# Attention's output normalisation and projection, merged into attention's last chunk

### Which function is being tuned?

```python
scores = jnp.einsum('bhqd,bhkd->bhqk', q, k) * hd ** (-0.5)
...
attn = jax.nn.softmax(scores + bias[None], axis=-1)
o = jnp.einsum('bhqk,bhkd->bhqd', attn, v).transpose(0, 2, 1, 3).reshape(B, T, D)
return o @ out_w.T + out_b
...
x = x + _mhsa(_ln(x, g_mhsa, b_mhsa), a_ng, a_nb, qkv_w, qkv_b, rel_w, out_w, out_b)
x = x + _conv(_ln(x, g_conv, b_conv), c_ng, c_nb, pw1_w, pw1_b, dw_w, dw_b, bn_g, bn_b, pw2_w, pw2_b)
...
h = _ln(x, c_ng, c_nb)
```

### What was edited?

The block's end between attention and what follows is gone, and with it the explicit load of ScalarE's table there. For seven units of tokens (all of the first six chunks' 2624 queries) VectorE spreads the denominators within 32 rows by a shuffle, takes a reciprocal and multiplies, while the last chunk runs; TensorE projects them after tiles 7, 12, 14 and 18 of that chunk, into banks 5 and 6, and VectorE adds them to `U`. The last chunk's scores go round five banks in place of seven. Its 512 queries follow in two halves of 256 columns, read from bank 7 without a copy, with logarithm and exponential on ScalarE. The steps of the layer norms that need only earlier tokens stand among those steps and ahead of them; the order lists of the three engines say where.

```diff
-            LAST_SLOTS = 7
+            LAST_SLOTS = 5
+            PROJ_BANK, TAIL_BANK = [5, 6, 5, 6], [2, 3]
...
+                    if i == LAST:
+                        for u in PROJECTED_AT.get(j, ()):
+                            pe_project(pe, u)
...
+            OUT_UNITS = [(0, 0), (0, 1), (1, 0), (1, 1), (2, 0), (3, 0), (2, 1)]
+            PROJECTED_AT = {7: (0, 1), 12: (2, 3), 14: (4,), 18: (5, 6)}
+            ADDED_AFTER = {2: ((0, 0, 2),), 4: ((1, 0, 2),), 6: ((2, 0, 1), (3, 0, 1), (2, 1, 2))}
+            DEN_ROW = [HD] * SCORE_ROWS
+            TAIL = AWIDTHS[LAST] // 2
+            ON = hall
+            TDEN, TLOG, TINV = G[:, 0:2 * TAIL], G[:, 2 * TAIL:3 * TAIL], Z2[:, 0:2 * TAIL]
+
+            def unit_tokens(u):
+                c, h = OUT_UNITS[u]
+                first = HALF * h + CH * c
+                return slice(first, min(first + CH, AT0[LAST]))
+
+            def unit_width(u):
+                return unit_tokens(u).stop - unit_tokens(u).start
+
+            def inverse_of(u):
+                half = (G, Z2)[u // NCH]
+                return half[:, CH * (u % NCH):CH * (u % NCH) + unit_width(u)]
+
+            def dve_unit(dve, u):
+                t = unit_tokens(u)
+                copied = next(m for m in range(NAC) if AT0[m + 1] >= t.stop)
+                dve.wait_ge(o_copied, copied + 2)
+                dve.stream_shuffle(inverse_of(u), OS[:, t], DEN_ROW).then_inc(den_ready, 1)
+                dve.wait_ge(den_ready, u + 1)
+                dve.reciprocal(inverse_of(u), inverse_of(u)).then_inc(rden_ready, 1)
+                dve.wait_ge(rden_ready, u + 1)
+                dve.tensor_tensor(ON[:, t], OS[:, t], inverse_of(u), ALU.mult).then_inc(on_ready, 1)
+
+            def pe_project(pe, u):
+                c, h = OUT_UNITS[u]
+                if c >= 2:
+                    pe.wait_ge(u_ready, PROJ_U + c - 1)
+                pe.wait_ge(on_ready, u + 1)
+                pe.matmul(ps[64 * h:64 * h + 64, PROJ_BANK[c], 0:unit_width(u)], wo_sb[:, :], ON[:, unit_tokens(u)],
+                          start=True, stop=True).then_inc(proj_ready, 1)
+
+            def dve_add_unit(dve, c, h, end):
+                units = [OUT_UNITS.index((c, k)) for k in range(h, end)]
+                dve.wait_ge(proj_ready, max(units) + 1)
+                rows, n = slice(64 * h, 64 * end), unit_width(units[0])
+                cols = slice(CH * c, CH * c + n)
+                add = dve.scalar_tensor_tensor(U[rows, cols], ps[rows, PROJ_BANK[c], 0:n], par[rows, PCOL["out_b"]:PCOL["out_b"] + 1],
+                                               U[rows, cols], ALU.add, ALU.add)
+                if end - h == 2:
+                    add.then_inc(u_ready, 1)
+
+            def tail_part(k):
+                return slice(TAIL * k, TAIL * (k + 1))
+
+            def tail_tokens(k):
+                return slice(AT0[LAST] + TAIL * k, AT0[LAST] + TAIL * (k + 1))
+
+            def dve_tail_spread(dve, k):
+                if k == 0:
+                    dve.wait_ge(o_part, LAST * KT + (KT + PV_SLOTS))
+                dve.stream_shuffle(TDEN[:, tail_part(k)], ps[:, 7, tail_part(k)], DEN_ROW).then_inc(den_ready, 1)
+
+            def act_tail_log(act, k):
+                act.wait_ge(den_ready, len(OUT_UNITS) + k + 1)
+                act.activation(TINV[:, tail_part(k)], TDEN[:, tail_part(k)], ACT.Ln).then_inc(lden_ready, 1)
+
+            def act_tail_inverse(act, k):
+                act.wait_ge(lden_ready, k + 1)
+                act.activation(TDEN[:, tail_part(k)], TINV[:, tail_part(k)], ACT.Exp, scale=-1.0).then_inc(rden_ready, 1)
+
+            def dve_tail_scale(dve, k):
+                dve.wait_ge(rden_ready, len(OUT_UNITS) + k + 1)
+                dve.tensor_tensor(ON[:, tail_tokens(k)], ps[:, 7, tail_part(k)], TDEN[:, tail_part(k)], ALU.mult).then_inc(on_ready, 1)
+
+            def pe_tail_project(pe, k):
+                pe.wait_ge(on_ready, len(OUT_UNITS) + k + 1)
+                pe.matmul(ps[64:128, TAIL_BANK[k], tail_part(k)], wo_sb[:, :], ON[:, tail_tokens(k)], start=True, stop=True).then_inc(proj_ready, 1)
+
+            def dve_tail_add(dve, k):
+                dve.wait_ge(proj_ready, len(OUT_UNITS) + k + 1)
+                cols = slice(AT0[LAST] - HALF + TAIL * k, AT0[LAST] - HALF + TAIL * (k + 1))
+                dve.scalar_tensor_tensor(U[64:128, cols], ps[64:128, TAIL_BANK[k], tail_part(k)], par[64:128, PCOL["out_b"]:PCOL["out_b"] + 1],
+                                         U[64:128, cols], ALU.add, ALU.add).then_inc(u_ready, 1)
+
+            PE_TAIL = "c0 c1 w0 v0 v1 p0 p1 c2 c3 C0 v2 C1 v3 V0 C2 V1 C3 V2 V3".split()
+            ACT_TAIL = "s0 g0 g1 i0 i1 l0 e0 l1 e1 s2 S0 l2 e2 l3 e3 L0 E0 S2 L1 E1 L2 E2 L3 E3".split()
+            DVE_TAIL = "k1 s1 d0 d1 m0 m1 a0 a1 n0 n1 k3 s3 n2 K1 S1 n3 N0 K3 S3 N1 N2 N3".split()
+
+            def pe_attention(pe):
                 pe.wait_ge(high_landed, 16 * 4 * HEADS * len(SCATTERED))
                 pe.wait_ge(low_landed, 16 * 2 * HEADS * len(SCATTERED))
                 for i in range(NAC):
                     pe_chunk(pe, i)
-                for k in range(KT - LAG, KT):
+                for k in range(KT - LAG, KT - 1):
                     pe_values(pe, LAST, k)
-
-            @block.scalar
-            def _(act):
+                pe.wait_ge(exp_ready, LAST * NEXP + EXP_SLOTS + NEXP - LAST_SLOTS + 2)
+                for step in PE_TAIL:
+                    if step[0] == "w":
+                        pe_values(pe, LAST, KT - 1)
+                    elif step[0] == "p":
+                        pe_tail_project(pe, int(step[1]))
+                    else:
+                        pe_norm_step(pe, step, LN_CONV, U, Z, CS["conv"], u_ready, PROJ_U, norm_ready, NCH * LN_CONV)
+
+            def act_attention(act):
                 for i in range(NAC):
                     act_chunk(act, i)
-
-            @block.vector
-            def _(dve):
+                for step in ACT_TAIL:
+                    if step[0] == "g":
+                        act_tail_log(act, int(step[1]))
+                    elif step[0] == "i":
+                        act_tail_inverse(act, int(step[1]))
+                    else:
+                        act_norm_step(act, step, LN_CONV, "cb_conv")
+
+            def dve_attention(dve):
                 dve_lone_heads(dve)
                 for m in range(1, NAC):
                     begin = ahead(m)
@@ -1146,12 +1257,22 @@
                     if m < LAST:
                         for p in range(steps_ahead_of_rows(m - 1), ahead(m + 1)):
                             dve_max_step(dve, m + 1, p)
-                for i in range(LAST - 1, NAC):
-                    dve_copy(dve, i)
-
-
-
-        with nc.Block() as block:
+                for u in range(len(OUT_UNITS)):
+                    if u == 1:
+                        dve_copy(dve, LAST - 1)
+                    dve_unit(dve, u)
+                    for c, h, end in ADDED_AFTER.get(u, ()):
+                        dve_add_unit(dve, c, h, end)
+                for step in DVE_TAIL:
+                    if step[0] == "d":
+                        dve_tail_spread(dve, int(step[1]))
+                    elif step[0] == "m":
+                        dve_tail_scale(dve, int(step[1]))
+                    elif step[0] == "a":
+                        dve_tail_add(dve, int(step[1]))
+                    else:
+                        dve_norm_step(dve, step, LN_CONV, Z, Z2, "cb_conv")
+
             NB = (NHT + 3) // 4
             TC = QC // TOK
             PAIRS = EXPERTS // 2
@@ -1393,24 +1514,7 @@
                     pe.wait_ge(act_ready, c + 1)
                     pe.matmul(ps[:, c, 0:CH], pw2_sb[:, :], Z[:, hcol(c)], start=True, stop=True).then_inc(pw2_ready, 1)

-                def project(u):
-                    c, h = u // 2, u % 2
-                    pe.wait_ge(on_ready, u + 1)
-                    pe.matmul(ps[64 * h:64 * h + 64, 4 + c, 0:CH], wo_sb[:, :], Z[:, hcol(u % 4)], start=True, stop=True).then_inc(proj_ready, 1)
-
-
-                for u in range(2 * NCH):
-                    c, h = u // 2, u % 2
-                    if u >= 4:
-                        pe.wait_ge(lden_ready, u - 3)
-                    pe.matmul(ps[:, u % 4, 0:CH], tb("headsum"), OS[:, HALF * h + CH * c:HALF * h + CH * (c + 1)], start=True, stop=True).then_inc(den_ready, 1)
-                    if u >= 3 and u % 2:
-                        project(u - 3)
-                        project(u - 2)
-                project(2 * NCH - 2)
-                project(2 * NCH - 1)
-
-                pe_norm_pair(pe, LN_CONV, U, Z, CS["conv"], u_ready, PROJ_U, norm_ready, NCH * LN_CONV)
...
-                act.preload_act_table_set(LN_EXP)
-
-                def inverse(u):
-                    act.wait_ge(den_ready, u + 1)
-                    if u >= NCH:
-                        act.wait_ge(on_ready, u - NCH + 1)
```

(79 more changed lines are left out.)

### What did one profiled run look like?

The page is one execution under the profiler, slowest core; times in us unless marked ns, Lnnn a source line. Parts: engine busy times, 40 slices in busy tenths (PEclk is TensorE's granted clock), DMA queues, the critical chain, the costliest instruction groups (busy, mean ns, idle before and its releaser), DMA issues. The chain is left out here.

```text
span 942.1 us, 19280 instructions; the slowest of 8 cores (934.8 to 942.1 us)
## 1 busy us (share of the span) xinstructions
PE 867.8 (92%) x7869; PEld 327.4 (35%) x7869; DVE 702.2 (75%) x1006; ACT 619.2 (66%) x1197; POOL 157.2 (17%) x144
## 2 busy tenths in 40 slices
PE   3999999798798999999999999999898998899998
PEld 2543444343433333222222222233234444334333
DVE  2669777547899999999898989840068648877776
ACT  2655665876345677888888887899964287554543
POOL 0499700007200000000000000000010001243443
PEclk9999999999899999999999999999998999899999
DMA  9000000003400000000000000000000000065342
GB/s 210 5 2 1 1 1 1 0 0 96 111 2 2 2 2 1 1 2 1 2 2 1 1 2 1 2 2 1 2 0 1 1 1 1 2 127 121 87 108 72
DMA packets 19160, 23.09 MB, mean 25 GB/s; under 512 B 9920, under 2 KB 16992, under 8 KB 18912
## 3 DMA queue, kind: packets, MB, share of 16 engines
q1 hardware_dynamic: 18272, 19.60, 9.4%
q0 software_dynamic: 512, 1.61, 0.7%
q10 hardware_dynamic: 288, 0.66, 0.2%
HBM read 16.06 MB, written 0.97 MB: 18 GB/s over the span
## 5 line engine op out<-in xcount | busy, mean ns | idle before, releaser
L1100 ACT ACTIVATE PR<-ps 128x512 f32<-128x512 f32 (+2 forms) x700 | 333.8, 636 | 93.4 <-PE ps L1058 90.5
L755 DVE TENSOR_REDUCE pmx<-ps 128x2 f32<-128x896 f32 x343 | 356.2, 1088 | 32.0 <-PE ps L743 29.0
L1058 PE MATMUL ps<-QB,KB 104*32 104x512 f16 (+2 forms) x2800 | 201.0, 358 | 5.8 <-ACT PR L1100 3.2
L1028 PE MATMUL ps<-PR,V 128*32 128x512 f32 (+2 forms) x1400 | 165.2, 546 | 1.1 <-ACT PR L1100 1.1
L463 DVE TENSOR_TENSOR PR<-PR 128x784 f32<-128x784 f32 x100 | 98.3, 1037 | 33.3 <-ACT PR L549 33.2
L1058 PEld LDWEIGHTS ps<-QB,KB 104*32 104x32 f16 x2800 | 62.1, 95 | 145.6 <-ACT PR L1100 99.0
L549 ACT ACTIVATE PR<-ps 128x784 f32<-128x784 f32 x100 | 75.9, 826 | 53.8 <-PE ps L418 53.3
L743 PE MATMUL ps<-G,hall 64*128 64x448 f16 x560 | 92.1, 358 | 11.9 <-DVE pmx L755 11.7
L1338 ACT ACTIVATE PR<-ps 128x448 f32<-128x448 f32 x112 | 60.7, 543 | 59.6 <-PE ps L1286 57.4
L1376 DVE TENSOR_TENSOR PR<-PR,ps 128x448 f32<-128x448 f32 x112 | 66.9, 621 | 28.9 <-ACT PR L1338 28.9
L1656 POOL TENSOR_SCALAR X<-X,par 128x392 f32<-128x392 f32 x4 | 5.1, 1286 | 440.3 <-POOLq L1001 440.3
(11 more groups left out here) (232 smaller groups left out, 849.5 us busy)
## 6 DMA issues: line engine op xcount, KB each, us to landing
KB<-gate_rows SPq DMA_DIRECT2D x96, 112.0 KB, 3.0
KB<-in_w_e SPq DMA_DIRECT2D x2, 512.0 KB, 8.4
QB<-Z SPq DMA_DIRECT2D x8, 112.0 KB, 3.1
KB<-G SPq DMA_DIRECT2D x8, 112.0 KB, 3.4
xt<-in_x SPq DMA_DIRECT2D x2, 392.0 KB, 7.9
out<-V SPq DMA_DIRECT2D x7, 112.0 KB, 2.6
QB<-Z SPq DMA_DIRECT2D x8, 84.0 KB, 2.9
KB<-G SPq DMA_DIRECT2D x8, 84.0 KB, 2.7
```

The lines of the kernel that those rows point to most:

```text
L755: dve.tensor_reduce(pmx[:, 2 * n:2 * n + 2, kc:kc + 1], ps[:, 3 + 2 * (g % 2):5 + 2 * (g % 2), 0:QC], AX.X, ALU.max).then_inc(max_read[g % ...
L1028: mm = pe.matmul(ps[32 * h:32 * h + 32, 7, 0:w], V[:, k, 32 * h:32 * h + 32], PR[:, k % PV_SLOTS, h, 0:w], start=(k == 0), stop=(k == KT - 1))
L1058: mm = pe.matmul(ps[KEY_TILE * q:KEY_TILE * (q + 1), score_bank(i, n), 0:AWIDTHS[i]], KB[0:MROW + MROWS, h, keys], QB[0:MROW + MROWS, h, c ...
L1100: act.activation(PR[:, j % PV_SLOTS, h, 0:AWIDTHS[i]], ps[:, score_bank(i, n), 0:AWIDTHS[i]], ACT.Exp).then_inc(exp_ready, 1)
```

### What were the times without the change?

| what | value |
|---|---|
| time, median of 3 runs (lowest to highest) | 941.4 us (940.8 to 943.52) |
| the profiled execution's own time | 943.93 us |
| its span, slowest core (all cores) | 942.1 us (934.8 to 942.1) |
| TensorE busy, share of the span | 867.8 us, 92% |
| VectorE busy | 702.2 us, 75% |
| ScalarE busy | 619.2 us, 66% |
| 648 to 660 us (last chunk), busy of 12.00 us | TensorE 11.69, ScalarE 12.00, VectorE 0.00 |
| 686 to 692 us (output projection), busy of 6.00 us | TensorE 5.86, ScalarE 2.96, VectorE 1.91 |

### What did the forecast say?

ScalarE was taken to pace attention's last chunk, with a serial 28.3 us chain behind it. The third centering product 13.1 us earlier, less 1.0 us chunk growth, gave about 12 us: 929.2 us, 8 chances in 10 for 925.0 to 934.5.

### What happened to the run time?

The edit saved 1.3% of the run time.

The kernel became faster: 929.43 and 931.28 us against 940.8 to 943.94 us before, a ratio of 0.9873 with a 95% interval of 0.9852 to 0.9894, that is 12 us less (10 to 14). Two further timed executions (987.5 and 1039.0 us) fell into a state in which the cores of a die are granted a lower clock whatever the kernel, and are left out.

A forecast was written before the change was run, and what follows sets the result against it.

The forecast's parts named there:

- the chunk would grow by about 1 us: Attention's last chunk: inserted projections lengthen it by about 1 us, not by their whole 4.7 us, as TensorE catches up between insertions.
- A pair of projections was put at 1.35 us of TensorE and seven at 4.7 us: Last chunk: projections cost TensorE at most 0.68 us each, a pair delaying the scores by 1.35 us.
- The five score banks were put at 2 us of work for ScalarE: Last chunk: five banks hold about 4 x 0.49 = 2 us of exponentials, against a pair's 1.35 us delay.
- six steps of an estimated 0.55 us, 3.3 us: Behind the chunk, each half of the last 512 queries: spread, logarithm, exponential, product, projection, addition, 3.3 us in all.
- out of the way by then: First two chunks' variances, claimed done before the third centering product, which was to start near 683.8 us instead of 696.89.
- 12.1 us were forecast: Third centering product: 13.1 us earlier, less 1.0 us for the chunk's growth, about 12 us net.
- the rest of the norm pair would stay about as long: From the third centering product to the norm pair's end: 11.9 us, claimed to stay about as long.
- For the missing block end alone, 1 us was expected: Kernel before without block end and table load: about 1 us less, near 941 us, ratio 0.999, if hidden work is the gain.
- The fear that the clock would fall in the chunk: Last chunk: late projection input idles TensorE, 3.5 us a tile for a dozen tiles, 18 us lost, end near 948; slower 0.06.

### Why was the prediction nearly right, and where it missed?

The main cause of the 12 us is the work that moved under the last chunk. In that chunk ScalarE's exponentials set the pace and VectorE was idle for 46 us; five sixths of the queries now go through spread, reciprocal, product, projection and addition there. From the last value product to the third centering product, the first that needs any of the last 512 queries, 16.37 us became 3.42 us. Two kernels show that it is the place of this work: with the same instructions moved behind the chunk the kernel took 961.0 us, 29 us later at the end of the norm pair and slower than before; with them under the chunk and a block end put back, 933.5 us, still 0.83% faster than before (0.54% to 1.13%). Merging the blocks alone gave a ratio of 1.0017 (1.0000 to 1.0034), no gain. Of the 11.07 us by which the norm pair ends sooner in the trace, 1.94 us went with the block end put back and 1.54 us with the last 512 queries in one piece; the rest was not split further.

Step by step, the prediction put it thus:

- That the chunk would grow by about 1 us and not by the whole of the projections' time: it grew by 1.22 us (49.10 to 50.32), and the reason given held in part. A pair of projections was put at 1.35 us of TensorE and seven at 4.7 us, from a row of the kernel before in which the second product had to wait for VectorE; a pair took 0.81 us and a single one 0.80 us, 3.2 us for the four insertions. The Trainium skill, "TensorE: Matmul & The Clock Gate", in "Part 3: Packing small matmuls — row/col tiling", says that small matmuls at different tile positions of the array run concurrently, and that the output's start partition in PSUM sets the column. The trace agrees, since the two 64-row outputs of a pair lie in different halves of PSUM's partitions, and cost 0.81 us against 0.80 us for one. The five score banks were put at 2 us of work for ScalarE, more than an insertion. Yet ScalarE ran dry at each of the four, for 0.12 to 0.36 us, since the value products follow the projections before the next scores: at the first insertion 1.62 us passed between scores. Insertions cheaper than forecast and a stock that covered less of them gave about the forecast growth; that is luck. The banks by themselves cost nothing: the kernel before with five in place of seven needed the same 49.10 us.
- That six steps of an estimated 0.55 us, 3.3 us, would stand between the last value product and the third centering product: 3.42 us. The halves made this possible; in one piece the six steps took 4.96 us. They do not halve the time because a step of half the width takes more than half as long: VectorE's product took 0.42 us at 256 columns and 0.69 us at 512. The Trainium skill, "VectorE: DVE Perf Modes", in "The TRN2 errata — SBUF-src ops pay a fixed extra latency per instruction", puts a 32-bit tensor_tensor addition of N columns at (N+151)/0.96 ns. The trace's products agree: that formula gives 0.424 and 0.691 us.
- The step that failed: that the last value product would end as soon behind the exponentials as before, with the first two chunks' variances "out of the way by then". Two centering products run ahead of it on TensorE (1.58 us) and the two variances behind it. The last value product ended 2.22 us behind the last exponential, against 1.12 us before. With the chunk's growth, the third centering product came 10.63 us earlier, where 12.1 us were forecast. Putting the value product first did not win this back: it ended 1.01 us sooner, and the third centering product started 0.42 us later. Half of what it lost (0.71 of 1.43 us) went to ScalarE, whose order was left as it was.
- That the rest of the norm pair would stay about as long: 11.50 us against 11.94 us, 0.44 us shorter. That the first two chunks were further on by then may be the reason; no run tests it.

The terms thus add up to 11.07 us by the trace (1.22 and 1.10 us lost, 12.95 and 0.44 us won), where 12.1 us were forecast; the time's own 12 us have an interval of 10 to 14, which holds both. The times, 929.43 and 931.28 us, lie nearer to the forecast 929.2 us than the traced sum does, and that is luck too. For the missing block end alone, 1 us was expected, three times too much: it brought 0.32 us. In the changed kernel the border costs more, 1.94 us: with the block end put back, the spread of the denominators starts 3.20 us behind the last value product in place of 0.14 us, behind the two centering products and VectorE's steps on them, while the last value product ends 1.12 us sooner.

The fear that the clock would fall in the chunk did not come true, as no projection there waited for its input: the granted clock stayed at 1.00. With the same work behind the chunk it did come true: the granted clock was 0.50 from 690 to 710 us.

### What carries over to other kernels?

Look for an engine that has nothing to do under a long stretch that another engine paces, and move finished parts of the following stage there, even in a form that costs more work; check first that the inserted pieces, with what follows them before the next supply, are short against what the pacing engine has queued. What cannot move is cut into pieces that follow one another through the engines. Early work for an engine in the serial tail is not free: its time is paid ahead of the last operand or behind it, and moving it in some engines' orders alone can leave another engine's order in the way.

### What did the hardware show that was not expected?

VectorE's reciprocal took 2.60 us for 392 columns and 1.85 us for 272, that is 6.3 ns for each column more, where the product took 0.57 and 0.44 us, about 1 ns for each. Here seven of them paid only where VectorE was idle.

With the seven units' work moved behind the last chunk, TensorE waited 3.97 us for the first projection's input, and the clock fell. One stretch of that kernel, with the busy times of TensorE, its weight loads, VectorE, ScalarE and GpSimd, then the granted clock:

```profile
690.00:700.00 10.00, 3.13 (x4) 0.58 (x4) 9.83 (x11) 0.00 (x0) 0.00 (x0) 0.50 0.00 0
```

The granted clock is 0.50 of full speed, the lower of its two levels (1.2 of 2.4 GHz), and a projection took 1.57 us in place of the 0.87 us that it took under the chunk. The Trainium skill, "TensorE: Matmul & The Clock Gate", in "Part 1: The HAM clock gate", calls the throttled state the default, which activity releases. This trace agrees: 0.50 while TensorE was busy for 3.13 of 10 us, and 1.00 in the dense chunk ahead of it. VectorE set the pace in that stretch, so what the clock alone cost there was not measured apart.
